# Attention scores from pairs of float16 halves, with projections one step ahead and VectorE's work on a triple put ahead of the batch chains

## The chip, the cores and the metric

The kernel runs on one core of a Trainium2 chip. The metric is the device time of one execution in microseconds (us). [...]

The engines are named as in the profile: PE is TensorE (PEld its weight loads), DVE is VectorE, ACT is ScalarE, POOL is GpSimd, SP is SyncE with its DMA queue. PSUM is the memory that PE writes its products to.

## The reference

128 images of 2 x 104 x 104 pixels become 169 tokens of 128 numbers each (shifted patches, a normalisation over the image, a convolution). Then come attention and a layer of eight experts:

```python
h = tok(x)                                             # 128 x 169 x 128
n = layernorm(h)
q, k, v = (sigmoid(n @ w) for w in (Wq, Wv, Wk))
score = q @ k.T / sqrt(128)                            # per image, 169 x 169
masked = where(triu(ones, bool), -inf, score)          # a token sees earlier ones only
h = h + softmax(masked) @ v                            # row 0 attends to nothing
xt = layernorm(h)
probs = softmax(xt @ Ws + bs)                          # 8 experts
y = gelu(xt @ W1[e] + b1[e]) @ W2[e] + b2[e]           # e = argmax(probs)
out = h + y * max(probs)
```

## The kernel before

It has three stages: the tokens (0 to 231 us of the profiled span), the attention (231 to 553 us) and the experts (from 553 us). The change touches the attention alone, which is the function `attention`.

**Triples and steps.** Attention works on three images at a time, a triple: 507 token columns, cut in four tiles of 126 or 127 rows. There are 43 triples, and a loop of 47 steps, n = 0 to 46, is written out on each engine in a fixed order; the engines meet at semaphores. PE, DVE, ACT, POOL and SP each carry out their own list strictly in order. In step n PE does for triple n the projections to queries and keys (`queries_keys`, lines L1283 to L1285), the values (`values`, L1296 to L1298) and the scores (`scores`, L1304, L1324, with a mask product at L1308), and for earlier triples `attend(n-1)` (L1337 to L1340), `transposes(n-1)` (L1349) and `logits(n-2)` (L1362). `ranks` (L1373, L1376) follow once for each batch.

**Halves.** A float32 operand that is to be multiplied by float16 products is kept as two float16 parts, high and low, and three products (high x high, high x low, low x high) are summed in PSUM. The projections and the values are made so: `x_high` on ACT (L953) and `x_low` on DVE (L1022) make the parts of the input. The scores are float32 products: `tanh_qk` on ACT (L959) writes tanh of half the queries and keys, and `plus_one_q` (L963) adds one to the queries.

**What follows a triple.** `tanh_v` (L969) and `exp_scores` (L976) on ACT feed `attend`. On DVE `add_attended` (L1077, L1084) divides, adds the input rows and writes the result into the ring `payload`; `moments` (L1090 to L1098) makes mean and variance of each row with `bn_stats` and `bn_aggr`. PE transposes these rows, ACT copies them (`copy_hT`, L982), PE makes the logits of the experts.

**Batches.** Two to five triples form a batch (sizes 2, 3, 5, 5, 5, 5, 5, 4, 3, 3, 3). A batch that ends with triple m has three chains on DVE: `rstd` in step m+2 (L1107 to L1119, the reciprocal root by Newton's steps), `read_logits` and `choose` in step m+3 (L1144 to L1179: expert of each row), `read_ranks` and `place` in step m+4 (L1191 to L1217: place of each row among its expert's). Between choose and place PE makes the `ranks` at the end of step m+3. This text calls the steps m+2 and m+3 of a batch a root step and a choose step; there are eight such pairs from step 11 on: 11 and 12, 16 and 17, 21 and 22, 26 and 27, 31 and 32, 35 and 36, 38 and 39, 41 and 42. POOL then scatters the batch's rows to the experts' regions (L933).

**Side work.** In steps 7, 11, 15, ... 35 ACT and DVE each cast one part of the experts' weights to its two halves (`w_hi` L1007, `w_lo` L1254). In steps 3 to 5 DVE splits a bias (`split_b2`), and from step 29 on it makes a table of the experts' first slots.

In step n DVE's list before the change is: `read_ranks`, `read_logits`, `x_low(n+1)`, `place`, `choose`, `rstd`, `add_attended(n-1)`, `moments(n-1)`, side work. ACT's is `copy_hT(n-2)`, `x_high(n+1)`, `tanh_qk(n)`, `plus_one_q(n)`, exponentials of a batch's logits, `tanh_v(n)`, `exp_scores(n)`, `w_hi`.

## Time and profile before

| | us |
|---|---|
| median of 3 runs | 878.5 (876.13 to 879.14) |
| the profiled execution | 872.94 |
| its span in the profile | 870.8 |
| PE busy in the span | 784.8 |
| PEld busy | 722.4 |
| DVE busy | 677.1 |
| ACT busy | 628.4 |
| POOL busy | 566.2 |

2.1 us of the profiled execution lie around its span. A busy engine isn't always one that sets the time: PE's instructions overlap each other, so the distance between the starts of two neighbours tells more than the duration of one.

### The profile page before, as it was taken

The page shows a single profiled execution, that of the slowest core. Times are in us where ns is not written, and L with a number is a line of the kernel's source. Part 1 is how long each engine was busy: PE and PEld are TensorE (multiplying, and loading weights), DVE is VectorE, ACT ScalarE, POOL GpSimd, SP SyncE. Part 2 cuts the span into 40 slices and gives each one's busy share as a digit, 9 for nine tenths or more (in the row PEclk, how much of TensorE's full clock was granted, in tenths as well). Part 3 has the DMA queues.
Part 4 walks back from the last instruction along what each step waited for, and adds up shares of the span by engine and source line. Part 5 has one row for each costly group of instructions (what it writes and reads, how often), then busy time and mean ns, then how long its engine had stood idle before and what let it go on. Part 6 is the DMA issues. An engine that isn't in the chain of part 4 may idle for free.

```text
span 870.8 us, 26337 instructions
## 1 busy us (share of the span) xinstructions
PE 784.8 (90%) x7921; PEld 722.4 (83%) x7934; DVE 677.1 (78%) x2568; ACT 628.4 (72%) x1381; POOL 566.2 (65%) x660
## 2 busy tenths in 40 slices
PE   3689999999599999999999899799999799997993
PEld 3679999999388888888897888589989699896993
DVE  5889999999758665766767666799888598885882
ACT  1868999998665566666655465589989599895992
POOL 3749999999304416474474766777778567675674
PEclk9899999999699999999999999799999899998997
DMA  8979898983313223233332235233333323232210
GB/s 348 418 315 329 286 334 300 323 313 142 134 37 106 78 74 111 64 116 94 96 83 65 78 86 130 85 118 103 90 87 92 82 58 95 78 94 66 72 46 4
DMA packets 71691, 122.62 MB, mean 141 GB/s; under 512 B 11890, under 2 KB 59467, under 8 KB 68744
## 3 DMA queue, kind: packets, MB, share of 16 engines
q1 hardware_dynamic: 59144, 98.09, 34.0%
q0 software_dynamic: 12416, 22.87, 8.1%
q8 instruction: 71, 1.16, 0.6%
q14 instruction: 60, 0.49, 0.2%
HBM read 85.86 MB, written 36.12 MB: 140 GB/s over the span
## 4 chain that ended last, share of the span: by engine, by line
PE 60%; DVE 6%; issue 4%; ACT 2%; POOL 1%; DVEq 0%; ACTq 0%; POOLq 0%
PE bank L1304 5%; PE bank L1823 5%; PE bank L1824 5%; PE bank L1825 5%; PE bank L1844 5%; PE bank L1843 4%; PE bank L1845 4%; PE bank L1362 4%; PE bank L1337 4%; PE bank L1340 3%; PE bank L1811 3%; PE bank L1283 2%; PE bank L1285 2%; PE bank L1284 2%; PE bank L1349 1%
## 5 line engine op out<-in xcount | busy, mean ns | idle before, releaser
L933 POOL DMA_INDIRECT rows_by_expert<-attn_payload,attn_row_index x171 | 170.8, 999 | 173.8 <-DVE attn_row_index L1217 124.4
L1676 POOL DMA_INDIRECT out<-hnT x184 | 207.2, 1126 | 82.3 <-issue 42.1
L1707 ACT ACTIVATE hnT<-bank,b_sb 128x256 f32<-128x256 f32 x368 | 144.1, 482 | 1.9 <-PE bank L1825 1.4
L693 PE MATMUL bank<-tok_scaled_weights,tok_x_row 128*128 128x128 f32 x1192 | 140.6, 275 | 1.3 <-ACT tok_scaled_weights L363 0.8
L693 PEld LDWEIGHTS bank<-tok_scaled_weights,tok_x_row 128*128 128x128 f32 x1192 | 139.3, 192 | 1.2 <-DVE tok_scaled_weights L607 0.5
L1843 PE MATMUL bank<-w_hi,hnT 128*128 x736 | 131.4, 221 | 0.0
L1845 PE MATMUL bank<-w_hi,hnT 128*128 x736 | 131.0, 221 | 0.0
L1844 PE MATMUL bank<-w_lo,hnT 128*128 x736 | 130.9, 221 | 0.0
L1759 DVE TENSOR_TENSOR hnT<-hnT 128x1024 f16<-128x1024 f32 x92 | 112.6, 1224 | 19.9 <-ACT hnT L1716 17.7
L451 POOL TENSOR_SCALAR tok_scaled_weights<-tok_w,tok_gamma 128x128 f32<-128x128 f32 x169 | 114.8, 691 | 14.0 <-PE bank L678 10.1
L363 ACT ACTIVATE tok_scaled_weights<-tok_w,tok_gamma 128x128 f32<-128x128 f32 x358 | 113.7, 396 | 3.2 <-PE bank L693 3.0
L1823 PE MATMUL bank<-hnT,w_hi 128*128 128x256 f16 x368 | 102.5, 279 | 1.1 <-issue 0.7
L1824 PE MATMUL bank<-hnT,w_hi 128*128 128x256 f16 x368 | 102.5, 279 | 0.0
L1825 PE MATMUL bank<-hnT,w_lo 128*128 128x256 f16 x368 | 102.5, 279 | 0.0
L1716 ACT ACTIVATE hnT<-hnT 128x1024 f16<-128x1024 f32 x92 | 96.8, 1053 | 0.1
L1844 PEld LDWEIGHTS bank<-w_lo,hnT 128*128 128x128 f16 x736 | 72.7, 99 | 1.8
L1843 PEld LDWEIGHTS bank<-w_hi,hnT 128*128 128x128 f16 x736 | 72.7, 99 | 1.5
L1304 PE MATMUL bank<-attn_tanh_qk 128*127 128x169 f32 (+2 forms) x344 | 73.2, 320 | 0.5 <-ACT attn_tanh_qk L963 0.5
L969 ACT ACTIVATE attn_tanh_v_and_twos<-bank 128x512 f32<-128x512 f32 x43 | 25.7, 597 | 65.9 <-PE bank L1298 65.9
L1845 PEld LDWEIGHTS bank<-w_hi,hnT 128*128 128x128 f16 x736 | 72.6, 99 | 0.0
L976 ACT ACTIVATE attn_exp_scores<-bank 128x807 f32<-128x807 f32 x43 | 36.2, 843 | 49.9 <-PE bank L1308 49.9
L1770 DVE SCALAR_TENSOR_TENSOR hnT<-bank,hnT 128x128 f32<-128x128 f32 x184 | 56.0, 345 | 17.6 <-PE bank L1845 13.4
(227 smaller groups left out, 2025.1 us busy)
## 6 DMA issues: line engine op xcount, KB each, us to landing
tok_x_row<-x_tiles SPq DMA_DIRECT2D x11, 3328.0 KB, 12.3
hnT<-rows_by_expert SPq DMA_DIRECT2D x92, 132.0 KB, 2.3
h_rows<-tok_h_row SPq DMA_DIRECT2D x13, 832.0 KB, 12.5
hnT<-x_img SPq DMA_DIRECT2D x7, 1352.0 KB, 17.0
attn_h_in<-h_rows SPq DMA_DIRECT2D x42, 192.0 KB
attn_w_ffn_f<-w SPq DMA_DIRECT2D x8, 512.0 KB, 4.2
tok_x_row<-x_tiles SPq DMA_DIRECT2D x2, 1536.0 KB, 31.5
out<-hnT POOLq DMA_INDIRECT x184
```

Source lines behind the costliest of these rows:

```text
L451: nc.gpsimd.tensor_scalar(out, w[:, v, :], gamma[:, t:t + 1, v], None, ALU.mult).then_inc(s_wgp, 1)
L693: last = nc.tensor.matmul(o, tile(t, k), wg[:, t % 4, k, :], start=False, stop=k == TILES_IN - 1 and i == n - 1)
L933: nc.gpsimd.indirect_dma_start(out=kept.by_expert[:, :], out_offset=bass.IndirectOffsetOnAxis(ap=idx[0:rows, b % 4, TILES * j + k:TILES * ...
L1304: return nc.tensor.matmul(s_ps[0:n_keys, at:at + n], tqk[:, 1, keys:keys + n_keys], tqk[:, 0, x:x + n], start=True, stop=False)
L1676: nc.gpsimd.indirect_dma_start(out=self.out[:, :], out_offset=bass.IndirectOffsetOnAxis(ap=pay[:, j % SLOT_UNROLL, k, D + 3:D + 4].bitcast ...
L1707: last = nc.scalar.activation(g[:, j % 2, c, :], up_ps[j % 2][c // 2][:, c % 2 * SLOT:(c % 2 + 1) * SLOT], ACT.Gelu, bias=kept.b1[:, bass. ...
L1823: nc.tensor.matmul(u, hi, xh[:, j % 2, :], start=True, stop=False)
L1824: nc.tensor.matmul(u, hi, xl[:, j % 2, :], start=False, stop=False)
L1825: last = nc.tensor.matmul(u, lo, xh[:, j % 2, :], start=False, stop=True)
L1843: nc.tensor.matmul(o[:, k, :], ghi, whi, start=False, stop=False)
L1844: nc.tensor.matmul(o[:, k, :], ghi, wlo, start=False, stop=False)
L1845: last = nc.tensor.matmul(o[:, k, :], glo, whi, start=False, stop=k == 1 and c == FC - 1)
```

## The change

It makes the scores of the two float16 halves of tanh's output: `qk_high` on ACT writes the high parts of keys and queries (the queries with one added), `qk_low` on DVE the low parts, and each float32 score product becomes three float16 products. PE makes the queries and keys of triple n+1 in step n, after `attend(n-1)` and ahead of the logits; values come first in the step. DVE's `qk_low(n)` and `add_attended(n-1)` go ahead of the batch chains, `moments(n-1)` and `x_low(n+2)` behind them. `bn_aggr` goes; `rstd` makes mean and variance of a whole batch from the two halves that `bn_stats` leaves, with six more instructions.

```diff
                 def tanh_qk(p):
                     act.wait_ge(s_qkps, p + 1)
                     if p >= 1:
+                        act.wait_ge(s_qk, 2 * p)
+                    nc.scalar.activation(tqk[:, :, :], qk_ps, ACT.Tanh, scale=0.5 / W_SCALE).then_inc(s_tqk, 1)
+
+                def qk_high(p):
+                    act.wait_ge(s_tqk, p + 1)
+                    if p >= 1:
                         act.wait_ge(s_sps, p)
-                    nc.scalar.activation(tqk[:, :, :], qk_ps, ACT.Tanh, scale=0.5 / W_SCALE).then_inc(s_tqk, 1)
-
-                def plus_one_q(p):
-                    act.wait_ge(s_tqk, p + 1)
-                    nc.scalar.activation(tqk[:, 0, :], tqk[:, 0, :], ACT.Identity, bias=1.0).then_inc(s_qk, 1)
+                    nc.scalar.activation(qk_hi[:, 1, :], tqk[:, 1, :], ACT.Copy).then_inc(s_qkhi, 1)
+                    nc.scalar.activation(qk_hi[:, 0, :], tqk[:, 0, :], ACT.Identity, bias=1.0).then_inc(s_qkhi, 1)
...
+                x_high(1)
+                tanh_qk(0)
                 experts_step = experts.scalar(act)
                 for n in range(STEPS):
+                    if 0 <= n - 1 < TRIPLES:
+                        exp_scores(n - 1)
+                    if n < TRIPLES:
+                        qk_high(n)
                     if 0 <= n - 2 < TRIPLES:
                         copy_hT(n - 2)
-                    if n + 1 < TRIPLES:
-                        x_high(n + 1)
-                    if n < TRIPLES:
-                        tanh_qk(n)
-                        plus_one_q(n)
-                    if (b := batch_ending(n - 3)) is not None:
-                        exp_logits(b)
                     if n < TRIPLES:
                         tanh_v(n)
-                        exp_scores(n)
+                    if n + 2 < TRIPLES:
+                        x_high(n + 2)
                     if (part := w_part(n)) is not None:
...
+                    if n + 1 < TRIPLES:
+                        tanh_qk(n + 1)
+                    if (b := batch_ending(n - 3)) is not None:
+                        exp_logits(b)
...
+                def qk_low(p):
+                    for i, (k, one) in enumerate(((1, 0.0), (0, 1.0))):
+                        dve.wait_ge(s_qkhi, 2 * p + i + 1)
+                        nc.vector.scalar_tensor_tensor(out=qk_lo[:, k, :], in0=tqk[:, k, :], scalar=one, in1=qk_hi[:, k, :],
+                                                       op0=ALU.add, op1=ALU.subtract).then_inc(s_qk, 1)
...
                     for k in range(TILES):
-                        last = nc.vector.bn_stats(bn6[0:ROWS[k], k, :], pay[0:ROWS[k], slot(p), k, 0:D])
+                        last = nc.vector.bn_stats(bn6[0:ROWS[k], b % 2, p - BATCHES[b][0], k, :],
+                                                  pay[0:ROWS[k], slot(p), k, 0:D])
                     last.then_inc(s_bn, 1)
-                    dve.wait_ge(s_bn, p + 1)
-                    for k in range(TILES):
-                        last = nc.vector.bn_aggr(pay[0:ROWS[k], slot(p), k, D:D + 2], bn6[0:ROWS[k], k, :])
-                    last.then_inc(s_mv, 1)
...
-                    dve.wait_ge(s_mv, first + n)
-                    nc.vector.tensor_scalar(v, var, LN_EPS, None, ALU.add).then_inc(s_root, 1)
+                    mean, mean2, m2, m2_2 = (bn6[:, b % 2, 0:n, :, i] for i in (1, 4, 2, 5))
+                    dve.wait_ge(s_bn, first + n)
+                    nc.vector.tensor_tensor(u, mean, mean2, ALU.subtract)
+                    nc.vector.tensor_tensor(v, m2, m2_2, ALU.add)
+                    nc.vector.tensor_tensor(y, mean, mean2, ALU.add).then_inc(s_root, 1)
+                    dve.wait_ge(s_root, done + 1)
+                    nc.vector.tensor_tensor(u, u, u, ALU.mult)
+                    nc.vector.tensor_scalar(pay[:, at:at + n, :, D], y, 0.5, None, ALU.mult).then_inc(s_root, 1)
+                    dve.wait_ge(s_root, done + 2)
+                    nc.vector.scalar_tensor_tensor(out=v, in0=u, scalar=D / 4.0, in1=v, op0=ALU.mult, op1=ALU.add)\
+                        .then_inc(s_root, 1)
+                    done += MOMENTS
+                    dve.wait_ge(s_root, done)
+                    nc.vector.tensor_scalar(v, v, 1.0 / D, LN_EPS, ALU.mult, ALU.add).then_inc(s_root, 1)
...
-                    if n + 1 < TRIPLES:
-                        x_low(n + 1)
                     if n == 0:
+                        x_low(1)
                         more_inits()
-                    if n == 1:
-                        centre_w_s()
-                    if placing is not None:
-                        place(placing)
-                        if choosing is not None:
+                    if n < TRIPLES:
+                        qk_low(n)
+                    if 0 <= n - 1 < TRIPLES:
+                        add_attended(n - 1)
+                    if choosing is not None:
+                        if placing is not None:
+                            place(placing)
                             read_logits(choosing)
-                    if choosing is not None:
                         choose(choosing)
                     if rooting is not None:
                         rstd(rooting)
+                    if placing is not None and choosing is None:
+                        place(placing)
                     if 0 <= n - 1 < TRIPLES:
-                        add_attended(n - 1)
                         moments(n - 1)
+                    if n == 1:
+                        centre_w_s()
+                    if n + 2 < TRIPLES:
+                        x_low(n + 2)
                     split_b2(n)
...
+                    def products(at, keys, n_keys, x, n, last=False):
+                        k_hi, k_lo = (t[:, 1, keys:keys + n_keys] for t in (qk_hi, qk_lo))
+                        q_hi, q_lo = (t[:, 0, x:x + n] for t in (qk_hi, qk_lo))
+                        s = s_ps[0:n_keys, at:at + n]
+                        nc.tensor.matmul(s, k_hi, q_hi, start=True, stop=False)
+                        nc.tensor.matmul(s, k_hi, q_lo, start=False, stop=False)
+                        nc.tensor.matmul(s, k_lo, q_hi, start=False, stop=last)
...
-                    pe.wait_ge(s_qk, p + 1)
+                    pe.wait_ge(s_qk, 2 * (p + 1))
...
+                queries_keys(0)
                 for n in range(STEPS):
                     if n < TRIPLES:
-                        queries_keys(n)
+                        values(n)
+                    if 0 <= n - 1 < TRIPLES:
+                        attend(n - 1)
+                    if n + 1 < TRIPLES:
+                        queries_keys(n + 1)
                     if 0 <= n - 2 < TRIPLES:
...
                         logits(n - 2)
...
-                    if 0 <= n - 1 < TRIPLES:
-                        attend(n - 1)
                     if n < TRIPLES:
-                        values(n)
                         scores(n)
                     if 0 <= n - 1 < TRIPLES:
                         transposes(n - 1)
```

Three places show the new order. The first is DVE in a choose step of a batch of five, before the change (`attn_x_lo` is x_low, `attn_one_hot` the end of choose, `attn_denominators` the start of add_attended):

```order
L1144 TENSOR_TENSOR attn_logits<-bank,attn_payload 128x160 [waits attn_place_step,attn_rstd2,attn_logits_ps]
L1022 TENSOR_TENSOR attn_x_lo<-hnT,attn_x_hi 128x507 [waits attn_v_ps,attn_x_hi]
L1155 TENSOR_TENSOR attn_logits<-attn_logits,b_s_sb 128x160 [waits attn_logits_read]
L1158 TENSOR_REDUCE attn_max_logit<-attn_logits 128x20 [waits attn_choice_step]
L1162 TENSOR_TENSOR attn_logits_less_max<-attn_logits,attn_max_logit 128x160 [waits attn_exp_logits,attn_choice_step]
L1168 SCALAR_TENSOR_TENSOR attn_tie_order<-attn_logits_less_max,constants 128x160 [waits attn_choice_step]
L1172 TENSOR_REDUCE attn_first_max<-attn_tie_order 128x20 [waits attn_choice_step]
L1179 SCALAR_TENSOR_TENSOR attn_one_hot<-attn_tie_order,attn_first_max 128x160 [waits attn_ranks_ps,attn_choice_step]
L1077 RECIPROCAL attn_denominators<-bank 128x4 [waits attn_o_ps]
```

The same place after it, from the end of the root step on:

```order
L1106 TENSOR_SCALAR attn_payload<-constants 128x4
L1111 BN_STATS attn_bn_stats2<-attn_payload 126x6 [waits attn_h2]
L1111 BN_STATS attn_bn_stats2<-attn_payload 128x6 x3
L1032 TENSOR_TENSOR attn_x_lo<-hnT,attn_x_hi 128x507 [waits attn_v_ps,attn_x_hi]
L1170 TENSOR_TENSOR attn_logits<-bank,attn_payload 128x160 [waits attn_place_step,attn_rstd2,attn_logits_ps]
L1038 SCALAR_TENSOR_TENSOR attn_qk_lo<-attn_tanh_qk,attn_qk_hi 128x507 [waits attn_qk_hi] x2
L1093 RECIPROCAL attn_denominators<-bank 128x4 [waits attn_o_ps]
L1100 SCALAR_TENSOR_TENSOR attn_payload<-bank,attn_denominators,attn_h_in 126x128 [waits attn_scattered0,attn_h_in1,attn_denominators]
L1100 SCALAR_TENSOR_TENSOR attn_payload<-bank,attn_denominators,attn_h_in 128x128 x3
L1181 TENSOR_TENSOR attn_logits<-attn_logits,b_s_sb 128x160 [waits attn_logits_read]
```

The six instructions of choose, the first of which is the last row, now stand behind the low halves and behind `add_attended`, which waits for PE's `attend`; ranks at the end of PE's step still wait for choose.

The second place is ACT around a cast of a weight part (`w_hi`), before:

```order
L976 ACTIVATE attn_exp_scores<-bank 128x807 [waits attn_o_ps,attn_scores_ps]
L1007 ACTIVATE w_hi<-attn_w_ffn_f 128x1024 [waits attn_w_part_loaded2]
L982 ACTIVATE attn_h_transposed<-bank 128x512 [waits attn_logits_ps,attn_hT_ps]
L953 ACTIVATE attn_x_hi<-hnT 128x507 [waits attn_v_ps]
L959 ACTIVATE attn_tanh_qk<-bank 128x1014 [waits attn_scores_ps,attn_qk_ps]
```

and after:

```order
L1013 ACTIVATE w_hi<-attn_w_ffn_f 128x1024 [waits attn_w_part_loaded2]
L962 ACTIVATE attn_tanh_qk<-bank 128x1014 [waits attn_qk_lo,attn_qk_ps]
L982 ACTIVATE attn_exp_scores<-bank 128x807 [waits attn_o_ps,attn_scores_ps]
L968 ACTIVATE attn_qk_hi<-attn_tanh_qk 128x507 [waits attn_scores_ps,attn_tanh_qk]
L969 ACTIVATE attn_qk_hi<-attn_tanh_qk 128x507
L988 ACTIVATE attn_h_transposed<-bank 128x512 [waits attn_logits_ps,attn_hT_ps]
```

The cast stood between the exponentials of one step and the copy of transposed rows that the next step's logits wait for; it now stands ahead of the tanh of the next triple, and the exponentials follow that.

The third place is PE at the beginning of a step, after the change (before it, the step began with the six projection products and the logits, ahead of `attend` and the values):

```order
L1329 MATMUL bank<-attn_projection_hi,attn_x_lo 127x128
L1371 MATMUL bank<-attn_tanh_v_and_twos,attn_exp_scores 126x129 [waits attn_h2,attn_tanh_v,attn_exp_scores]
L1371 MATMUL bank<-attn_tanh_v_and_twos,attn_exp_scores 126x129 x2
L1372 MATMUL bank<-attn_tanh_v_and_twos,attn_exp_scores 126x129
L1374 MATMUL bank<-attn_tanh_v_and_twos,attn_exp_scores 127x129 x3
L1314 MATMUL bank<-attn_x_hi,attn_projection_hi 128x507 [waits attn_tanh_qk,attn_x_lo]
```

The first row is the last product of the values, the last one the first projection product of the next triple. Between the end of the scores of one triple and the start of the next one's scores PE now has transposes, values, `attend`, projections and logits.

## Rows read from the trace of the kernel before

**Rows 1.** Busy time by stretch: length, then PE, PEld, DVE, ACT, POOL busy, clock, DMA:
```profile
252.92:288.89 35.97, 34.15 (x314) 29.95 (x312) 29.05 (x127) 20.81 (x33) 8.88 (x8) 1.00 0.32 97
288.89:541.73 252.84, 242.34 (x2189) 214.97 (x2184) 168.28 (x772) 149.41 (x227) 139.12 (x140) 0.99 0.31 89
```
**Rows 2.** Timeline of PE, step 10 (start, duration, line, tiles, count):
```profile
305.12 0.38 PE L1283 MATMUL bank<-attn_x_hi,attn_projection_hi 128*128 128x507 f16 x1
...
306.40 0.95 PE L1362 MATMUL bank<-attn_w_s_centred,attn_h_transposed 128*128 128x8 f32 x8
307.21 0.91 PE L1337 MATMUL bank<-attn_tanh_v_and_twos,attn_exp_scores 128*126 128x129 f32 x6
...
308.85 0.22 PE L1296 MATMUL bank<-attn_projection_hi,attn_x_hi 128*126 128x128 f16 x1
...
309.55 0.43 PE L1304 MATMUL bank<-attn_tanh_qk 128*126 128x126 f32 x2
...
311.23 0.60 PE L1349 MATMUL bank<-constants,attn_payload 126*128 126x126 f32 x4
311.67 0.38 PE L1283 MATMUL bank<-attn_x_hi,attn_projection_hi 128*128 128x507 f16 x1
```
**Rows 3.** Timeline of ACT, steps 10 and 11:
```profile
311.43 0.84 ACT L976 ACTIVATE attn_exp_scores<-bank 128x807 f32<-128x807 f32 x1 [1.08 <-PE bank L1308]
...
312.64 0.63 ACT L953 ACTIVATE attn_x_hi<-hnT 128x507 f16<-128x507 f32 x1
```
**Rows 4.** Timeline of DVE, step 11 (a root step):
```profile
313.31 0.69 DVE L1022 TENSOR_TENSOR attn_x_lo<-hnT,attn_x_hi 128x507 f16<-128x507 f32 x1 [1.59 <-ACT attn_x_hi L953]
313.91 0.17 DVE L1107 TENSOR_SCALAR attn_var_eps<-attn_payload 128x20 f32<-128x20 f32 x1
...
316.13 0.17 DVE L1077 RECIPROCAL attn_denominators<-bank 128x4 f32<-128x4 f32 x1
...
317.38 0.16 DVE L1090 TENSOR_SCALAR attn_payload<-constants 128x4 int32<-128x4 f32 x1
...
318.40 0.38 DVE L1098 BATCH_NORM_AGGREGATE attn_payload<-attn_bn_stats 126x2 f32<-126x6 f32 x4
```
**Rows 5.** Timeline of DVE, end of step 11 and step 12 (a choose step):
```profile
319.95 1.22 DVE L1254 SCALAR_TENSOR_TENSOR w_lo<-attn_w_ffn_f,w_hi 128x1024 f16<-128x1024 f32 x1 [1.16 <-ACT w_hi L1007]
321.09 0.32 DVE L1144 TENSOR_TENSOR attn_logits<-bank,attn_payload 128x160 f32<-128x160 f32 x1
...
321.92 0.32 DVE L1155 TENSOR_TENSOR attn_logits<-attn_logits,b_s_sb 128x160 f32<-128x160 f32 x1
...
323.69 0.33 DVE L1179 SCALAR_TENSOR_TENSOR attn_one_hot<-attn_tie_order,attn_first_max 128x160 bf16<-128x160 f32 x1
```
**Rows 6.** Timeline of PE, step 36 and the attention's end (in brackets: idle before):
```profile
493.58 1.03 PE L1362 MATMUL bank<-attn_w_s_centred,attn_h_transposed 128*128 128x8 f32 x8 [2.57 <-DVE attn_logits L1144]
...
543.30 0.57 PE L1337 MATMUL bank<-attn_tanh_v_and_twos,attn_exp_scores 128*126 128x129 f32 x3
...
553.30 0.27 PE L1373 MATMUL bank<-attn_one_hot,attn_upper_bf 128*128 128x104 bf16 x1 [4.10 <-DVE attn_one_hot L1179]
```
**Rows 7.** Timeline of ACT, steps 35 and 36, and the last exponentials:
```profile
490.06 1.05 ACT L1007 ACTIVATE w_hi<-attn_w_ffn_f 128x1024 f16<-128x1024 f32 x1
...
540.93 0.84 ACT L976 ACTIVATE attn_exp_scores<-bank 128x807 f32<-128x807 f32 x1 [1.08 <-PE bank L1308]
```
**Rows 8.** Timeline of PE, step 12: the ranks of a batch of five, then step 13:
```profile
326.89 0.24 PE L1373 MATMUL bank<-attn_one_hot,attn_upper_bf 128*128 128x168 bf16 x1
...
327.79 0.38 PE L1283 MATMUL bank<-attn_x_hi,attn_projection_hi 128*128 128x507 f16 x1
```
**Rows 9.** Busy time by stretch, behind waits of PE in steps 36 and 8:
```profile
494.50:498.00 3.50, 3.50 (x20) 3.50 (x21) 1.38 (x7) 0.31 (x1) 2.58 (x4) 0.51 0.13 38
293.10:296.60 3.50, 3.50 (x25) 3.50 (x23) 1.29 (x6) 0.05 (x1) 2.74 (x3) 0.51 0.13 38
```
**Rows 10.** Groups of weight loads from 300 to 327 us (busy us, mean ns):
```profile
L1296 PEld LDWEIGHTS bank<-attn_projection_hi,attn_x_hi 128*127 128x127 f16 x12 | 1.7, 139 | 0.0
```

More of the change, by code:

```diff
@@ L770, in attention @@
         tqk = sb("tanh_qk", [128, 2, TRIPLE])
+        qk_hi, qk_lo = (sb(n, [128, 2, TRIPLE], F16) for n in ("qk_hi", "qk_lo"))
         v1 = sb("tanh_v_and_twos", [128, TILES, D + 1])
@@ L775, in attention @@
         pay = sb("payload", [128, RING, TILES, PAY])
-        bn6 = sb("bn_stats2", [128, TILES, 6])
+        bn6 = sb("bn_stats2", [128, 2, BATCH, TILES, 6])
         ve, root, term = (sb(n, [128, BATCH, TILES]) for n in ("var_eps2", "rstd2", "newton_term"))
@@ L800, in attention @@
         lg_ps, rk_ps = kept.banks[7][:, 0:BATCH * TR], kept.banks[7][:, BATCH * TR:BATCH * TR + (BATCH * TILES + 1) * EXPERTS]
-        s_init, s_qkps, s_tqk, s_qk = sem("a_init"), sem("qk_ps"), sem("tanh_qk"), sem("qk")
+        s_init, s_qkps, s_tqk, s_qk = sem("a_init"), sem("qk_ps"), sem("tanh_qk"), sem("qk_lo")
+        s_qkhi = sem("qk_hi")
         s_phi, s_plo, s_xhi, s_xlo = sem("projection_hi"), sem("projection_lo"), sem("x_hi"), sem("x_lo")
@@ L806, in attention @@
         s_hin = [sem(f"h_in{i}") for i in range(HINS)]
-        s_tail, s_h2, s_bn, s_mv = sem("h2_tails"), sem("h2"), sem("bn2"), sem("mv2")
+        s_tail, s_h2, s_bn = sem("h2_tails"), sem("h2"), sem("bn2")
         s_root, s_rs = sem("newton_step"), sem("rstd2")
@@ L819, in attention @@
         NEWTON = 3
-        ROOT = 1 + 3 * NEWTON
+        MOMENTS = 3
+        ROOT = MOMENTS + 1 + 3 * NEWTON
         STEPS = TRIPLES + 4
@@ L1037, in more_inits @@
                     nc.vector.memset(d_mean[:, :], 1.0 / D).then_inc(s_init, 1)
-                    nc.vector.memset(pay[:, :, :, D:D + 2], 1.0).then_inc(s_init, 1)
+                    nc.vector.memset(bn6[:, :, :, :, :], 1.0).then_inc(s_init, 1)
                     nc.vector.tensor_copy(upper_bf[:, :], kept.col(C_UP, 128)).then_inc(s_init, 1)
@@ L1092, in moments @@
                     dve.wait_ge(s_h2, p + 1)
+                    b = batch_of(p)
                     for k in range(TILES):
[L1094 removed]
+                        last = nc.vector.bn_stats(bn6[0:ROWS[k], b % 2, p - BATCHES[b][0], k, :],
+                                                  pay[0:ROWS[k], slot(p), k, 0:D])
                     last.then_inc(s_bn, 1)
[L1096 to L1099 removed]
                 def rstd(b):
@@ L1301, in scores @@
                 def scores(p):
-                    def products(at, keys, n_keys, x, n):
-                        return nc.tensor.matmul(s_ps[0:n_keys, at:at + n], tqk[:, 1, keys:keys + n_keys], tqk[:, 0, x:x + n],
-                                                start=True, stop=False)
+                    def products(at, keys, n_keys, x, n, last=False):
[5 more added lines that the diff above has]
+                        nc.tensor.matmul(s, k_lo, q_hi, start=False, stop=last)
                     def mask(at, kind, n):
@@ L1323, in scores @@
                         pe.wait_ge(s_tail, (TILES - 1) * p)
-                    nc.tensor.matmul(s_ps[0:HEAD, E_1T:E_1T + TAIL], tqk[:, 1, X_H1:X_H1 + HEAD],
-                                     tqk[:, 0, X_T0 + TAIL:X_T0 + 2 * TAIL], start=True, stop=True)
+                    products(E_1T, X_H1, HEAD, X_T0 + TAIL, TAIL, True)
                     products(E_2T, X_H2, HEAD, X_T0 + 2 * TAIL, TOKENS)
```

## The prediction, made before the changed kernel was run

> **What bounds the kernel now.** I read the busy times by stretch first, then PE's timeline of one step, then that of VectorE (DVE) in a batch's two long steps, and last the waits. In the 252.84 us from step 8 to the end of step 42 PE is busy for 242.34 us, DVE for 168, ACT for 149 [rows 1]; POOL's 139 are scatters that nothing in a step waits for. A plain step is 305.12 to 311.67, 6.55 us without a gap on PE: projections 1.28, logits 0.81, attend 1.64, values 0.70, scores with masks 1.68, transposes 0.44 [rows 2]. So PE's own work sets a plain step. The 35 steps would take 229 us at that pace, with 6.3 us for ranks (0.90 for a batch of five [rows 8], less for a smaller one) about 235.5. The other 17 us are waits and half clock: PE stood 2.57 us for logits that had to be read behind a late list on DVE [rows 6], which began with a weight cast of 1.05 us on ACT [rows 7]; and behind such waits the granted clock was 0.51, its lower level, for two stretches of 3.5 us [rows 9], each of which lost about 1.7 us.
>
> **Scores.** Each float32 product of 126 or 127, 169 and 42 columns gives way to three of float16. The old five take 1.68 less four masks at 0.058 = 1.45 us. Float16 products with 127 columns of weights stand in the values: twelve in 0.70 us, 0.058 each [rows 2]. Bounds for a new one: 0.058 below; above, the 0.139 us that a weight load of 127 columns lasts [rows 10], if load and product took turns. I take 0.058 for 126, 127 and 42 columns, and for 169 a value on the line between 0.058 (128) and 0.213 (507 columns, 1.28 / 6): 0.075. That is 9 x 0.058 + 6 x 0.075 = 0.97, a saving of 0.48: a plain step becomes 6.07 us. That holds only if nothing else is late, which is the next question.
>
> **The round trip of a step.** The new scores wait for low halves, which wait for high halves, which stand behind the exponentials of the triple before on ACT. From the last score product: 0.20 to the start of the exponentials, 0.84 for them [rows 2, 3], two casts of 0.63 [rows 3], one pass of 0.69 on DVE as `x_low` takes [rows 4], some 0.1 for handing over: 3.1 us. PE meanwhile has transposes, values, attend, projections and logits, 4.87 us. So the added 0.63 us on ACT and the two passes on DVE are free in a plain step; without that cover each us on the trip would cost one. DVE's list there is 2 x 0.60 + 1.25 (316.13 to 317.38, add_attended) + 1.02 (317.38 to 318.40, with a wait that goes) + 0.60 = 4.1 us of 6.07 [rows 4].
>
> Cost of a pass of `qk_low`: 507 elements, float32 and float16 in, float16 out, the form of `x_low`, which takes 0.69 and frees DVE after 0.60 [rows 4]. Above, the 1.22 us of a 1024 wide pass of its operation [rows 5]; below, nothing shorter of this width is shown. I take 0.60.
>
> **Batches.** Here DVE gets more: `qk_low`, `add_attended` ahead of choose, and six more instructions in rstd. Those cost 0.6 (six at 0.10, none waiting) to 1.3 (six at 0.21, each waiting: eleven take 313.91 to 316.13 [rows 4]); three of them don't wait, so 0.93, and rstd takes 2.22 + 0.93 = 3.15. `bn_aggr`, 0.38 a step [rows 4], goes. Follow a pair of a root and a choose step of a batch of five, from the start of the first:
> - attend ends for its readers at 0.70 + 1.64 + 0.20 = 2.54;
> - add_attended 1.25, rstd 3.15, moments 1.02, x_low 0.60: 8.56;
> - read_logits 0.23 (321.09 to 321.92 less x_low [rows 5]), qk_low 1.20, add_attended 1.25, choose 2.10 (321.92 to 323.69, and 0.33): 13.34, with a handover 13.5.
>
> PE wants the ranks after two steps, at 12.1, and waits some 1.4 us; with 0.90 for the ranks a pair takes 14.4. Before, choose stood ahead of add_attended and PE didn't wait there.
>
> A weight part in the root step adds its `w_lo`, 1.14 (319.95 to 321.09 [rows 5]). So: three plain pairs (16, 21, 26) 43.2; 11 and 12, 15.5; 31 and 32, 15.9 with the first slots' table, my estimate; 35 and 36, a batch of four with more of that table, 16.0; 38 and 39, a batch of three, 13.6; 41 and 42, which have no further x_low to make, 13.0. Sum 117.2. The other 19 steps x 6.07 = 115.3. Together 232.5 against 252.84 [rows 1]: **20.3 us gained**. Of that the scores give 35 x 0.48 = 17. The casts of weights, now ahead of a tanh that isn't needed before the next step, give their waits; the longer pairs take some of it back.
>
> I keep the two stretches at half clock, since PE still waits by the batch: 3.4 us less, **16.9**.
>
> **Steps 3 to 7.** DVE is busy 29.05 us of 35.97 there [rows 1]. New: + 5 x 1.20 + 2 x 0.93 - 5 x 0.38 = 35.0. The profile doesn't count the gaps between an instruction and the one that waits for it, 0.04 each; some 45 of them and the handovers make 37.3. DVE is then the bound: **1.3 us lost**. Steps 0 to 2: 0.48 less in each, given back in step 0, where the low halves stand behind the initial fills; nothing.
>
> **The end.** From 541.73 to 553.30, 11.57 us, PE mostly waits for the last batch's chains, at the end 4.10 us for its choose [rows 6]. attend (before: 543.30 [rows 6], behind the logits, while exponentials had begun at 540.93 [rows 7]) comes some 1.4 us sooner and bn_aggr goes; rstd's 0.93 and `place`, now ahead of moments, take as much. Zero. The experts' stage has the same instructions. Transfers, POOL's scatters and SP's loads keep their order and wait for things that come no later in their step.
>
> **Sum.** 16.9 - 1.3 = 15.6, say 15.5: the profiled execution, 872.94 us, would become 857.4. The median of the three runs is 878.5, 5.6 above it; I take the same difference off that: **863.0 us**.
>
> **Rivals.**
> - *The passes on DVE cost more, and it ends slower.* Two passes enter both steps of a pair, since the root step's add_attended is due soon after them (2.4 against 2.54): four passes a pair, ten in steps 3 to 7, 42 in all. The gain is gone at 15.5 / 42 = 0.37 more, 0.97 us a pass. At the 1.14 of `w_lo` it would be 22 us more: 885. For it: the operation is `w_lo`'s. Against: half the width, and `x_low`. 0.04; between 0.70 and 0.90 a pass, a gain of 3 to 11: 0.12.
> - *Loads and products take turns.* 15 x 0.139 = 2.09 us against 1.45; 0.64 more a step is 27 us, of which at most the 17 us of present waits come back: about 888. Against it stand the values' rows, with the same weights' width at 0.058. 0.03. [...]
> - *Half clock at every batch.* PE now waits 1.4 us in each of ten pairs. If each brought a stretch as in rows 9, 10 x 1.7 - 3.4 = 13.6 us more: 876.6, no change. Against it: the two waits that had one were at the end of longer troubles, and the clock of the whole stretch was 0.99 [rows 1], with the chains of seven other batches in it. 0.07.
> - *PE stays the bound in batches and steps 3 to 7 too*, because DVE's chain is shorter than its pieces: 15 and 6 us more gained, 842. 0.05.
> - The remaining 0.69 are the forecast, with 8 to 22 us gained.
>
> **How the numbers follow.** A measurement of this kernel can tell about 0.3%, 2.6 us, from no change. Faster: forecast 0.69, PE as bound 0.05, dearer passes 0.12: 0.86. Same: half clock, 0.07. Slower: 0.04 + 0.03. The range 856 to 873 holds the forecast's own (856.5 to 870.5) and most of the dearer passes; left out are the rivals at 842, 877, 885 and 888 (0.19).
>
> **What would show it.** A plain step of PE of 6.0 to 6.15 us, float16 score products 0.06 to 0.08 us apart; `qk_low` at 0.69; PE's waits moved from the logits to the first product of the ranks, for choose, 1 to 1.5 us a batch; pairs of 14.4; the logits' waits nearly gone; steps 3 to 7 no shorter than before. Wrong would be a plain step above 6.4, PE waiting for `qk_low` in plain steps, or a clock of 0.50 in most choose steps.

## The result and the profile after

The changed kernel took 839.43 us (median of 4 runs, 839.34 to 839.65), the kernel before 877.32 in the same comparison: a ratio of 0.957 (95% interval 0.954 to 0.960). The forecast was faster, 863.0, with a range of 856 to 873; the time lies 17 us below its lower end. The profiled execution went from 872.94 to 839.65, 33.29 us less.

The view of busy time by stretch says where. First the changed kernel: steps 3 to 7, steps 8 to 42, from there to the last ranks, the experts' stage, and the four rounds of the loop in it (columns as in [rows 1]):

```profile
253.15:289.17 36.02, 32.82 (x339) 28.13 (x338) 33.22 (x126) 24.60 (x40) 8.83 (x8) 1.00 0.30 96
289.17:520.73 231.56, 222.75 (x2359) 196.61 (x2355) 200.75 (x752) 162.81 (x258) 147.07 (x136) 1.00 0.33 95
520.73:532.03 11.30, 4.44 (x37) 3.87 (x36) 9.38 (x51) 1.31 (x4) 8.66 (x9) 0.76 0.57 150
532.03:837.30 305.27, 282.77 (x3603) 262.48 (x3603) 250.80 (x583) 257.84 (x552) 235.20 (x203) 0.98 0.28 79
614.49:663.65 49.16, 48.31 (x624) 45.31 (x624) 42.95 (x96) 44.55 (x97) 39.11 (x34) 1.00 0.34 93
663.65:713.23 49.58, 48.32 (x625) 45.30 (x624) 43.04 (x96) 44.64 (x97) 39.52 (x34) 1.00 0.30 81
713.23:762.57 49.34, 48.27 (x625) 45.29 (x624) 43.02 (x96) 44.64 (x97) 39.28 (x34) 1.00 0.32 90
762.57:811.90 49.33, 48.22 (x626) 45.38 (x626) 42.97 (x96) 44.54 (x97) 39.28 (x34) 1.00 0.22 66
```

Then the kernel before, the experts' stage and the same four rounds (of the last one its first 50.25 us):

```profile
553.30:870.80 317.50, 288.44 (x3603) 266.70 (x3603) 250.24 (x583) 258.24 (x552) 222.20 (x199) 0.95 0.28 77
635.74:686.26 50.52, 48.43 (x624) 45.31 (x624) 44.09 (x100) 44.75 (x97) 40.16 (x35) 1.00 0.34 91
686.26:740.96 54.70, 50.82 (x624) 47.13 (x624) 41.78 (x92) 44.72 (x96) 35.71 (x32) 0.94 0.28 75
740.96:791.75 50.79, 48.33 (x624) 45.28 (x624) 44.15 (x100) 44.82 (x97) 37.79 (x34) 1.00 0.31 86
791.75:842.00 50.25, 46.18 (x560) 42.93 (x561) 37.68 (x85) 40.23 (x86) 29.51 (x29) 0.93 0.21 60
```

| stretch | before | after | gained | forecast |
|---|---|---|---|---|
| steps 3 to 7 | 35.97 | 36.02 | -0.05 | -1.3 |
| steps 8 to 42 | 252.84 | 231.56 | 21.28 | 16.9 |
| to the last ranks | 11.57 | 11.30 | 0.27 | 0 |
| experts' stage | 317.50 | 305.27 | 12.23 | 0 |
| ahead of step 3, and around the span | | | -0.44 | 0 |

So the attention did about what was forecast, and a stage of which the change touches no line gave 12 us more. In that stage PE ran the same 3603 products in both. The rounds show what differs: before, the second and fourth have a granted clock of 0.94 and 0.93 (as a share of full speed), the fourth has come to 560 of its 624 products after 50.25 us, and the view of PE's waits has, at the first transposes of the loop's rounds,

```profile
PE bank L1811 <- issue: 12.3, 4, 5.3
```

four waits with a sum of 12.3 us, the longest 5.3, in which PE waited for no other engine ("issue"): one where the loop begins and three at its turns, the jumps from the end of a round back to the loop's start. The first turn of the kernel before, and the same turn after:

```profile
690.14 0.68 PE L1811 MATMUL bank<-constants,hnT 128*128 128x128 f32 x2 [5.16 <-issue]
...
664.84 0.44 PE L1847 MATMUL bank<-constants,hnT 128*128 128x128 f32 x2 [1.19 <-issue]
```

In the view of waits after the change it is the third of these rows (now L1847), with 4.0:

```profile
PE bank L1407 <- DVE attn_one_hot L1205: 13.2, 11, 5.5
...
PE bank L1314 <- DVE attn_x_lo L1032: 5.9, 3, 4.3
PE bank L1847 <- issue: 4.0, 4, 1.2
PE bank L1338 <- DVE attn_qk_lo L1038: 1.6, 2, 0.8
```

The page has, per queue, packets and MB. The two queues that fetch instructions were, before,

```profile
q8 instruction: 71, 1.16, 0.6%
q14 instruction: 60, 0.49, 0.2%
```

and after

```profile
q8 instruction: 54, 0.88, 0.5%
q14 instruction: 45, 0.37, 0.1%
```

q8 is PE's: its packets are of 16 KB (54 are 0.88 MB), and in both traces one comes per 256 recorded instructions of PE, as long as PE goes straight on. Up to the loop's first turn the mean is 255.7 before, over 50 distances of 173 to 319, and 256.0 after, over 52 of 173 to 307; counted are products, weight loads and what PE's sequencer carries out. That is the thread the experiments follow.

The attention itself, by two engines. PE in a plain step of the changed kernel, from values to values:

```profile
301.36 0.22 PE L1327 MATMUL bank<-attn_projection_hi,attn_x_hi 128*126 128x128 f16 x1
...
305.77 0.25 PE L1338 MATMUL bank<-attn_qk_hi 128*126 128x126 f16 x1
...
306.27 0.24 PE L1338 MATMUL bank<-attn_qk_hi 128*127 128x169 f16 x1
306.34 0.24 PE L1339 MATMUL bank<-attn_qk_lo,attn_qk_hi 128*127 128x169 f16 x1
306.42 0.24 PE L1340 MATMUL bank<-attn_qk_hi,attn_qk_lo 128*127 128x169 f16 x1
...
307.44 0.22 PE L1327 MATMUL bank<-attn_projection_hi,attn_x_hi 128*126 128x128 f16 x1
```

A step is 6.08 us, and products of 169 columns are 0.075 apart (306.27 to 306.42 for two). DVE in steps 11 and 12, a root and a choose step:

```profile
309.96 0.18 DVE L1093 RECIPROCAL attn_denominators<-bank 128x4 f32<-128x4 f32 x1
...
311.22 0.19 DVE L1122 TENSOR_TENSOR attn_newton_term<-attn_bn_stats 128x20 f32<-128x20 f32 x1
...
314.41 0.16 DVE L1106 TENSOR_SCALAR attn_payload<-constants 128x4 int32<-128x4 f32 x1
...
317.21 1.28 DVE L1038 SCALAR_TENSOR_TENSOR attn_qk_lo<-attn_tanh_qk,attn_qk_hi 128x507 f16<-128x507 f32 x2
318.41 0.18 DVE L1093 RECIPROCAL attn_denominators<-bank 128x4 f32<-128x4 f32 x1
...
319.66 0.31 DVE L1181 TENSOR_TENSOR attn_logits<-attn_logits,b_s_sb 128x160 f32<-128x160 f32 x1
...
321.44 0.32 DVE L1205 SCALAR_TENSOR_TENSOR attn_one_hot<-attn_tie_order,attn_first_max 128x160 bf16<-128x160 f32 x1
```

add_attended 1.26, rstd 3.19, the two low halves 1.20. PE stands ahead of the ranks for the last of these, and at the attention's end again:

```profile
321.82 0.25 PE L1407 MATMUL bank<-attn_one_hot,attn_upper_bf 128*128 128x168 bf16 x1 [1.17 <-DVE attn_one_hot L1205]
...
532.03 0.27 PE L1407 MATMUL bank<-attn_one_hot,attn_upper_bf 128*128 128x104 bf16 x1 [5.54 <-DVE attn_one_hot L1205]
```

### The profile page after: what moved, and what is told of

Its sections match the earlier page's. It is cut to its first block, busy times and chain, and to the rows that moved or that the text cites. A ratio compares the mean times of both kernels' runs of the same rounds, so it can differ in the third digit from the quotient of the medians.

```text
span 837.3 us, 26846 instructions
## 1 busy us (share of the span) xinstructions
PE 759.6 (91%) x8148; PEld 697.3 (83%) x8149; DVE 718.5 (86%) x2548; ACT 647.8 (77%) x1424; POOL 587.9 (70%) x660
## 4 chain that ended last, share of the span: by engine, by line
PE 46%; DVE 16%; issue 5%; POOL 4%; ACT 1%; DVEq 0%; POOLq 0%; ACTq 0%
POOL out L1712 4%; PE bank L1859 4%; PE bank L1880 4%; PE bank L1861 4%; PE bank L1879 4%; PE bank L1860 4%; PE bank L1881 4%; DVE attn_payload L1100 3%; PE bank L1371 3%; PE bank L1374 2%; PE bank L1847 2%; PE bank L1396 2%; DVE attn_qk_lo L1038 2%; DVE attn_bn_stats L1111 1%; PE bank L1383 1%
## 5 line engine op out<-in xcount | busy, mean ns | idle before, releaser
L936 POOL DMA_INDIRECT rows_by_expert<-attn_payload,attn_row_index x171 | 184.3, 1078 | 145.3 <-DVE attn_row_index L1243 95.6
L1712 POOL DMA_INDIRECT out<-hnT x184 | 215.5, 1171 | 56.1 <-issue 46.3
L1879 PE MATMUL bank<-w_hi,hnT 128*128 x736 | 129.2, 219 | 0.0
L1881 PE MATMUL bank<-w_hi,hnT 128*128 x736 | 128.9, 219 | 0.0
L1880 PE MATMUL bank<-w_lo,hnT 128*128 x736 | 128.8, 219 | 0.0
L1859 PE MATMUL bank<-hnT,w_hi 128*128 128x256 f16 x368 | 101.2, 275 | 1.5 <-issue 0.5
L1860 PE MATMUL bank<-hnT,w_hi 128*128 128x256 f16 x368 | 101.1, 275 | 0.0
L1038 DVE SCALAR_TENSOR_TENSOR attn_qk_lo<-attn_tanh_qk,attn_qk_hi 128x507 f16<-128x507 f32 x86 | 55.2, 684 | 25.4 <-ACT attn_qk_hi L968 25.3
L1733 ACT ACTIVATE hnT<-bank 128x256 f16<-128x256 f32 x92 | 35.6, 387 | 29.2 <-PE bank L1847 26.2
## 6 DMA issues: line engine op xcount, KB each, us to landing
tok_x_row<-x_tiles SPq DMA_DIRECT2D x11, 3328.0 KB, 12.3
```

The lines of the kernel that those rows point to most:

```text
L936: nc.gpsimd.indirect_dma_start(out=kept.by_expert[:, :], out_offset=bass.IndirectOffsetOnAxis(ap=idx[0:rows, b % 4, TILES * j + k:TILES * ...
L1712: nc.gpsimd.indirect_dma_start(out=self.out[:, :], out_offset=bass.IndirectOffsetOnAxis(ap=pay[:, j % SLOT_UNROLL, k, D + 3:D + 4].bitcast ...
L1859: nc.tensor.matmul(u, hi, xh[:, j % 2, :], start=True, stop=False)
L1860: nc.tensor.matmul(u, hi, xl[:, j % 2, :], start=False, stop=False)
L1879: nc.tensor.matmul(o[:, k, :], ghi, whi, start=False, stop=False)
L1880: nc.tensor.matmul(o[:, k, :], ghi, wlo, start=False, stop=False)
```

## The experiments

Eleven kernels, all timed beside the kernel before, in four comparisons. In these the median of the kernel before was 874.0 to 880.7 us, while a_pe50, the changed kernel with a shift that does nothing, came within 0.4 us of the changed kernel timed in another; under 1 us between two comparisons is not read as a gain here. Stage is the experts' stage of the profiled execution, from the last ranks to the end of the span; wait is the longest of PE's waits at the loop's rounds; fetches are the packets of q8.

| kernel | median us | ratio to before (95%) | stage us | fetches | wait us |
|---|---|---|---|---|---|
| before + 128 on PE (b_pe128) | 861.29 | 0.987 (0.984 to 0.991) | 304.4 | 53 | 1.1 |
| before + 85 on ACT (b_act85) | 879.62 | 1.007 (1.004 to 1.009) | 322.9 | 80 | 5.7 |
| before + both (b_both) | 861.26 | 0.986 (0.984 to 0.989) | 303.7 | 53 | 1.1 |
| changed + 82 on PE (a_pe82) | 853.80 | 0.977 (0.974 to 0.980) | 320.4 | 82 | 5.6 |
| before + 40 on PE (b_pe40) | 882.89 | 1.005 (1.002 to 1.008) | 325.8 | 80 | 5.5 |
| changed + 50 on PE (a_pe50) | 839.81 | 0.953 (0.948 to 0.957) | 306.4 | 55 | 1.1 |
| new order, old scores (a_f32) | 841.63 | 0.959 (0.952 to 0.965) | 304.5 | 53 | 1.2 |
| old order, new scores (b_f16) | 910.69 | 1.037 (1.030 to 1.044) | 303.8 | 54 | 1.0 |
| ranks later (a_ranks_late) | 838.71 | 0.955 (0.948 to 0.961) | 306.7 | 54 | 1.2 |
| old scores in 16 steps (a_mixed) | 829.75 | 0.949 (0.948 to 0.951) | 304.0 | 54 | 1.2 |
| old scores in 12 steps (a_mixed12) | 830.77 | 0.950 (0.949 to 0.952) | 305.4 | 54 | 1.2 |

### Where PE's loop lies in its instruction stream

Both PE's and ACT's streams grew by the change. The first four kernels lengthen PE's stream, ACT's or both, by waits on semaphores that have already come, at a place where the engine stands idle at the start. On PE:

```diff
-                pe.wait_ge(s_cst, 16)
+                for _ in range(1 + 256):
+                    pe.wait_ge(s_cst, 16)
```

(two waits go into an instruction, so 256 make 128: beside its products PE has 10694 records in the trace of b_pe128, 10566 in that of the kernel before), and on ACT `act.wait_ge(s_img[0], 16)`, 170 times, between the first two `square_edges` (85 more records of ACT in b_act85, 2771 against 2686).

b_pe128: 

> The kernel before, with 128 more instructions in TensorE's stream: waits on a semaphore that has already come, two to an instruction, put where TensorE stands idle for 10.8 us at the start. Nothing is computed otherwise. Theory A (place of TensorE's loop in its instruction stream): TensorE's queue of instruction fetches brings 16 KB whenever 256 more instructions have been issued; in the kernel before the experts' loop crosses such a boundary some 24 instructions before its end, so that its first blocks are gone when it turns back, and two of its turns wait 5 us and have a stretch at the lower clock behind them. Moved by 128 instructions the loop should lie in one block fewer: fetches of that queue from 71 to about 54, TensorE's waits at the loop's turns from 12.3 us to about 4, no lower clock there, the experts' stage (last ranks to the end) from 317.5 to 306 to 308 us, and the total 9 to 12 us under the kernel before's; the attention unchanged. Theory B (the stage is shorter in the changed kernel because of ScalarE's stream or its other timing, not TensorE's place): no change, within 0.3%, and 71 fetches.

b_act85: 

> The kernel before, with 85 more instructions in ScalarE's stream (waits that have already come, in an idle stretch at the start), the number by which the changed kernel's stream of ScalarE is longer. Theory A (TensorE's place decides): the fetches of the queue that the other engines share fall from 60 to about 45, as in the changed kernel, but TensorE's stay at 71 and its two waits of 5 us stay: gain 0 to 4 us, from shorter turns of the loop (a turn without the 5 us wait lasts 50.5 us before and 49.3 after). Theory B (ScalarE's place decides): the experts' stage falls to 306 to 308 us, 9 to 12 us gained.

b_both: 

> The kernel before with both of these: 128 instructions on TensorE and 85 on ScalarE. Theory A: experts' stage 304 to 307 us as in the changed kernel (305.3), total some 12 us under the kernel before's, and what then still parts it from the changed kernel (21 us) is the attention alone. If the stage is shorter only because the attention before it ends otherwise (Theory C), it stays at 317 and the total does not change.

a_pe82: 

> The changed kernel with 82 more instructions on TensorE, which with the 430 that the change itself adds makes 512, two whole blocks of 256: the loop lies as it did in the kernel before. Theory A: TensorE's fetches go back from 54 to 70 or more, the two waits of 5 us and the stretches of lower clock return, the experts' stage goes from 305.3 to 314 to 318 us, and the total from 839.4 to 848 to 852 us. Theories B and C: within 0.3% of the changed kernel, 54 fetches.

The experts' stage by the view of busy time by stretch, in b_pe128, where nothing but these 128 instructions was added,

```profile
554.14:858.49 304.35, 282.24 (x3603) 262.11 (x3603) 249.95 (x583) 257.85 (x552) 221.26 (x199) 0.98 0.28 79
```

in b_act85

```profile
556.00:878.93 322.93, 288.09 (x3603) 265.81 (x3603) 250.49 (x583) 258.13 (x552) 222.16 (x199) 0.95 0.27 75
```

and in a_pe82

```profile
531.93:852.35 320.42, 286.04 (x3603) 264.28 (x3603) 250.66 (x583) 258.47 (x552) 227.58 (x203) 0.96 0.27 77
```

Theory A holds in all four. PE's stream alone takes the stage to 304 us, and 82 instructions give the changed kernel its slow turns back, and 15 us of stage. ACT's stream brings the fetches of q14 to 45, as in the changed kernel, and gains nothing; theories B and C fall. The sizes were less exact: b_act85 and a_pe82 came out slower than expected, since in their profiles all three turns are slow, in that of the kernel before two. So which turns are slow can vary without an edit of PE's stream (b_act85 has none). Whether it varies between executions of one kernel, and makes its times scatter, is not shown: all but two runs of the kernel before lie between 871.8 and 882.0 us and those of the changed one within 0.3 us, but b_pe128, with no slow turn in its profile, goes from 860.4 to 866.3.

Two more steps of the same edit, 40 and 50 instructions, ask whether any shift would do:

b_pe40: 

> The kernel before with 40 more instructions on TensorE in place of 128. The last fetch of TensorE ahead of the loop's first turn came 229 instructions before that turn in the kernel before (two slow turns), 106 in the kernel with 128 more (none), 146 in the changed kernel (none) and 229 in that with 82 more (three). With 40 it should be 269, that is 13 into the next block, with the loop's head in a block more. Theory A (the place decides): the waits of 5 us stay, 70 fetches or more, 874 to 882 us, no gain. Rival (any more instructions or waits at the start help, by a later phase of everything): 861 to 866 us.

a_pe50: 

> The changed kernel with 50 more instructions on TensorE: the last fetch should come 196 instructions before the loop's turn, 60 short of the next. Theory A, if the loop must only end within the block: no slow turn, 54 fetches, 838 to 842 us. If the engine already reads ahead that far, the slow turns are back: 848 to 855 us.

Both came as theory A has it (b_pe40 0.9 us above its range); 40 instructions move the loop and help nothing.

How far the loop's first turn (the branch back to its start) lies behind PE's last fetch ahead of it was counted in the records of the traces, where each packet of q8 and each instruction of PE has its time:

| kernel | last fetch at us | turn at us | recorded instructions between | PE's wait at this turn, us |
|---|---|---|---|---|
| before | 677.26 | 683.93 | 229 | 5.16 |
| b_act85 | 679.93 | 686.65 | 229 | 5.69 |
| a_pe82 | 655.79 | 662.53 | 229 | 5.58 |
| b_pe40, last but one | 676.66 | 685.07 | 278 | 5.51 |
| a_pe50 | 657.48 | 662.94 | 180 | 1.05 |
| changed | 658.22 | 662.61 | 146 | 1.19 |
| b_pe128 | 681.73 | 684.79 | 106 | 1.07 |

In b_pe40 one more fetch comes at 684.98, 5 instructions ahead of the turn. The six other good kernels have 94 (a_mixed) to 152 (a_ranks_late). The views show the same stretch, here of the kernel before and of the changed one, with products and weight loads alone (91 and 89, and 59 and 57), and with one fetch in each:

```profile
677.20:683.90 6.70, 6.70 (x91) 6.34 (x89) 5.85 (x14) 6.29 (x14) 5.48 (x5) 1.00 0.36 92
q8 instruction: 1, 0.02, 1.4%
658.20:662.60 4.40, 4.40 (x59) 4.14 (x57) 3.87 (x11) 4.20 (x10) 3.49 (x4) 1.00 0.35 99
q8 instruction: 1, 0.02, 1.3%
```

The count is good to some 15 instructions: up to this turn the trace of b_act85 has 12 records of PE more than that of the kernel before, whose PE stream is the same, and a_pe50 was expected to have 196. A round is 1630 recorded instructions, 6.4 blocks of 256. So the four kernels with slow turns have 229 and 278 here, the nine good ones 94 to 180. With 256 to a block, by the mean distance of fetches above, 229 is an estimated 27 ahead of a block's end and 278 some 22 into the next one; my expectation had the boundary 24 instructions ahead of the loop's end. Why a turn 27 ahead of it is slow no run shows, nor whether PE reads ahead, which the expectation of a_pe50 weighs. Behind a slow turn eight to ten fetches follow within a round; in the good kernels there is none in three rounds.

### The two halves of the change apart

a_f32 keeps the new order, with the new way to the variance, and takes the old scores (and 128 instructions of waits on PE, since the old scores need 430 instructions fewer); b_f16 does the reverse:

```diff
 # a_f32, against the changed kernel
-                    if n < TRIPLES:
-                        qk_low(n)
...
-                        qk_high(n)
+                        tanh_qk(n)
+                        plus_one_q(n)
 # b_f16, against the kernel before
-                        plus_one_q(n)
+                        qk_high(n)
...
                         centre_w_s()
+                    if n < TRIPLES:
+                        qk_low(n)
```

a_f32: 

> The order of the changed kernel (projections a step ahead and ahead of the logits, add_attended ahead of the chains, x's halves two steps ahead, the variance from raw statistics) with the scores of the kernel before (float32 products, no low halves), and 128 more instructions on TensorE so that the experts' loop lies well. To be read against the kernel before with its loop moved in the same way (861.3 us), and the changed kernel (839.4). Theory A (the scores' products carry the gain of the attention): plain steps of TensorE 6.5 to 6.6 us, and 855 to 859 us: only 3 to 6 of the 22 us come from the order. Theory B (the order carries it, since the waits of a batch and the lower clock are what was lost): 845 to 850 us.

b_f16: 

> The order of the kernel before with the scores of the changed kernel: high halves on ScalarE where it added one before, low halves on VectorE behind x_low, three float16 products for one of float32. Its loop lies as in the changed kernel. Theory A (the products carry it, and the low halves are in time in either order): plain steps 6.1 us, 842 to 848 us. Theory B (without the projections a step ahead VectorE stands waiting for the high halves at the head of each step, and choose and the logits' rows come late): TensorE waits for the low halves or the transposes in most steps, plain steps 6.4 us or more, and 855 to 870 us.

Both went the way of theory B and beyond its range. a_f32, steps 3 to 7, then steps 8 to 42 with the ranks of the last of them:

```profile
253.36:286.82 33.46, 33.46 (x314) 30.28 (x313) 28.29 (x119) 21.43 (x34) 8.79 (x8) 1.00 0.34 104
286.82:523.40 236.58, 235.63 (x2184) 212.80 (x2179) 157.24 (x680) 145.44 (x225) 144.57 (x138) 1.00 0.32 93
```

With float32 scores and the new order PE is busy for 235.63 of 236.58 us: 1 us of waits is left, and no lower clock. Against b_pe128 (861.29) the order alone gives 19.7 us (18.9 between the profiled executions), and the float16 scores another 2.2. b_f16 in the view of PE's waits:

```profile
PE bank L1320 <- DVE attn_payload L1095: 38.4, 23, 2.4
```

PE waits 23 times, inside the scores, until DVE's add_attended has read its PSUM; for add_attended stands behind the low halves and a batch's chains, and the low halves wait for tanh at each step's head (DVE waits for `qk_high` 35 times in steps 8 to 42, 41.2 us in all). The granted clock of its steps 8 to 42 is 0.91, where the kernel before has 0.99. Without the new order the new scores cost 49 us against b_pe128.

### Is there more to gain

In the changed kernel PE waits 7.7 us for choose in ten batches and 5.5 ahead of the last ranks. First a later place for the ranks:

```diff
                         attend(n - 1)
+                    if (b := batch_ending(n - 4)) is not None:
+                        ranks(b)
...
-                    if (b := batch_ending(n - 3)) is not None:
-                        ranks(b)
```

a_ranks_late: 

> The changed kernel with a batch's ranks on TensorE moved from the end of the step to behind attend of the next one, and their reading on VectorE behind the low halves. In the changed kernel TensorE waits 7.7 us in ten batches for choose ahead of the ranks, and 5.5 us ahead of the last. Theory A (TensorE's own work bounds the pairs once it need not wait for choose): 5 to 9 us less in the attention, 831 to 835 us. Theory B (VectorE's list is as long as the pair, so the wait turns up again at the logits, the scores or the transposes): within 2 us of 839.4. At the end the experts' first slots can fill the last wait: 0 to 4 us more.

Theory B: 0.7 us, no gain by the measure above. Waits turned up again at exponentials and logits (2.2 and 1.8 us), and the long steps with the one behind them lasted nearly as before in sum (steps 16 to 18: 19.73 us against 20.44). That DVE's list sets these steps is what theory B says; the next kernels test it. They take work from DVE, the low halves, in the steps where it is late, and pay with PE's float32 products there:

```diff
+        WHOLE = (4, 5, 6, 7, 11, 12, 17, 22, 27, 31, 32, 35, 36, 38, 39, 42)
...
                 def qk_low(p):
+                    if p in WHOLE:
+                        return
...
+                        if p in WHOLE:
+                            return nc.tensor.matmul(s, tqk[:, 1, keys:keys + n_keys], tqk[:, 0, x:x + n], start=True, stop=last)
```

(ACT then adds one to the queries in such a step, and makes the next step's tanh behind the exponentials; 128 instructions of waits on PE.)

a_mixed: 

> The changed kernel, but in 16 steps (4 to 7, the choose steps 12, 17, 22, 27, 32, 36, 39, 42, and the root steps 11, 31, 35, 38) the scores are float32 products as before, without the low halves on VectorE; 128 more instructions on TensorE so that the experts' loop lies well. Theory (VectorE's two passes of low halves, not choose's place as such, make TensorE wait in the long steps): these steps then go at TensorE's pace as they do with float32 scores everywhere (33.5 us for steps 3 to 7, 14.0 a pair), the plain steps at 6.08: 2.5 us less in steps 3 to 7 and some 7 in the pairs, 829 to 833 us in all. Rival: the low halves of the step behind, which come late there since its tanh waits for the scores, delay add_attended and give it back: 836 to 840.

a_mixed12: 

> The same with float32 scores in 12 steps (4 to 7 and the choose steps), low halves in the root steps. Theory: VectorE's list in a pair is one step's passes shorter (1.2 us), which is about the wait of 0.8 to 1.1 us that TensorE has there; pairs of 13.6 to 13.8, 828 to 832 us. Rival: as for the kernel with 16, 836 to 840.

Steps 3 to 7 in a_mixed:

```profile
252.69:285.91 33.22, 33.22 (x319) 29.74 (x318) 29.46 (x121) 21.00 (x34) 8.79 (x8) 1.00 0.34 106
```

PE is busy without a gap, 2.8 us less than in the changed kernel, and a pair such as 16 and 17 (from values to values) takes 6.08 + 7.78 where it took 6.08 + 8.25. Both kernels came in the theory's range, and the rival of 836 to 840 us falls. In a_mixed PE waits for choose ahead of the last ranks alone (4.4 us), so DVE's low halves are what made it wait in the long steps. At 829.75 us a_mixed is 9.7 us under the changed kernel and the fastest here; leaving the root steps' low halves in (a_mixed12) costs 1.0.

## Why the prediction was wrong, and where it was right

- **"The experts' stage has the same instructions"**, and so nothing to gain, is the step that failed: 12.23 us. The instructions are the same, but not their place in PE's stream, and the loop's turns depend on it. PE waits 8.3 us less there (4.0 against 12.3) and is busy 5.7 us less for the same products (282.77 against 288.44): before, 2.5 us of that are in the second round alone (50.82 against 48.32), which ran in part at half clock. 1.7 us of other idle time take the two back to 12.23. "issue: 12.3" could be read in the trace of the kernel before, and the prediction has no row from that stage.
- **"I keep the two stretches at half clock"** failed: 3.4 us. The clock is 1.00 throughout steps 8 to 42, though PE still waits up to 1.2 us in each batch. The five profiles with the old attention have two such stretches each in these steps (3.4 to 6.8 us at 0.50), the seven with the new order none or one (3.4 us, in a_pe50 and a_ranks_late). Why a wait brings one or not was not tried.
- **The medians.** I took the median's 5.6 us over the profiled execution along. The changed kernel's profiled execution is its median within 0.3 us, so 4.6 us more came off the median than off the profile (37.9 against 33.3). What makes the kernel before scatter, and the changed one not, is open, as said above.
- **The plain step** was right: 6.08 us forecast 6.07; products of 0.058 and 0.075.
- **The long steps** were right in size: qk_low 0.684 us (0.69), add_attended 1.26 (1.25), rstd 3.19 (3.15), a plain pair 14.35 (14.4). PE waits for choose where the prediction has it wait, but 7.7 us in ten batches, at most 1.2, and not 1.4 in each. Steps 8 to 42 without the clock: 231.56 against 232.5.
- **"Of that the scores give 35 x 0.48 = 17"** was right as arithmetic and wrong as a reason. The pieces that I counted as "give their waits" and "the longer pairs take some of it back" were far larger than that sentence has them. The order alone takes steps 8 to 42 from 252.84 to 236.58 us (a_f32), nearly all of the 17 us of waits and half clock above the 235.5 that the prediction itself worked out as PE's own work. Of the scores' 17 us only 5.0 are left in steps 8 to 42 (236.58 to 231.56). 7.9 of the other 12 are idle time of PE there (8.81 us against 0.95), most of it waits for choose in the long steps; in steps 3 to 7 the new scores even cost 2.6 (33.46 to 36.02).
- **Steps 3 to 7**: bound by DVE as said, but 36.02, not 37.3. The busy time was counted too high: 33.22 us, not 35.0. The other 2.8 us are no row of small gaps either: 1.9 of them are one wait of DVE for `qk_high`.
- **The rivals.** Loads and products don't take turns (products 0.058 apart, while a load lasts 0.138); the passes on DVE cost what was taken; no half clock per batch. "PE stays the bound", at 842, is nearest to the time, but for another reason: PE was not the bound in the pairs.

## What to carry to other kernels

Before calling a stage untouched because its code is, look at whether the profile has waits there that no engine ends ("issue") and at the fetches of the instruction queues: here the change upstream moved a later stage's loop in PE's stream, and 82 or 128 instructions there were worth 1 to 2% (839.43 to 853.80 us, 874.02 to 861.29), either way. Test it with instructions that do nothing, in both directions, before crediting the change. And split a change that has two halves in a 2 x 2 of kernels: here one half alone loses 49 us, the other alone has nine tenths of the attention's gain, and the sum had been right with the halves' shares wrong.

## What the runs showed of the hardware

In the nine good kernels PE ran three rounds of a loop of 1630 recorded instructions without a fetch, and waited 1.0 to 1.2 us at its turns. At 16 KB per 256 instructions, the packets' size and mean distance, a round is an estimated 102 KB. In the four others PE fetched eight to ten blocks of 16 KB behind each slow turn and stood still for 5.0 to 5.7 us there. A slow turn cost 5 to 7 us in all: 15.1 us for three (a_pe82 against the changed kernel), 21.5 for three (b_pe40 against b_pe128), 12.2 for two. Which instructions PE keeps, and how many, no run shows beyond this one loop.

The granted clock has two values in all thirteen traces, 1.00 and 0.50. The lower one came with these waits: each of the eleven slow turns (two before, three each in b_act85, a_pe82 and b_pe40) has a stretch of 3.4 to 10.2 us at 0.50 that begins within 7 us of the turn, and the rounds of the nine good kernels have none. Behind the first of them, in the kernel before, PE was busy throughout at 0.50:

```profile
690.20:693.70 3.50, 3.50 (x18) 2.42 (x19) 1.65 (x2) 2.32 (x5) 0.00 (x0) 0.50 0.19 49
```

Behind the waits of up to 1.2 us for choose the clock of the changed kernel stayed at 1.00 (steps 8 to 42). The fetches of the other engines (q14) made no difference that could be told: 85 instructions on ACT took them from 60 in b_pe128 to 45 in b_both, at 861.29 and 861.26 us.
